# Second attention of a fused encoder: V held in strips with the weights streamed, and main scores as pairs of 64-row half products

**Profile.** One profiled execution on the slowest core, in us unless ns is written; L12 is line 12 of the kernel. 1 busy time (PEld: TensorE's weight loads), 2 busy tenths in 40 slices (PEclk: granted clock), 3 DMA queues, 4 the chain that ended last, 5 costly groups with the idle time before them and its releaser, 6 DMA issues.

```text
span 1247.8 us, 22340 instructions
## 1 busy us (share of the span) xinstructions
PE 1066.6 (85%) x7200; PEld 881.0 (71%) x7200; DVE 677.3 (54%) x1577; ACT 417.8 (33%) x868; POOL 367.7 (29%) x238
## 2 busy tenths in 40 slices
PE   5489979887199999999999994978999999875765
PEld 4368867776178888888888882546878888764634
DVE  0366636666734444444444445975566766545555
ACT  0245555663022222222222212444344444343313
POOL 0000000222461460661506005507444544312104
PEclk8799989998599999999999997998798999786977
DMA  6411144331264414323300003520100011020243
GB/s 240 141 43 47 45 151 138 103 102 35 93 179 153 144 40 144 103 85 140 131 26 31 27 17 110 165 86 26 26 25 25 26 29 28 11 81 14 72 153 123
DMA packets 68699, 104.84 MB, mean 84 GB/s; under 512 B 15141, under 2 KB 53637, under 8 KB 66285
## 3 DMA queue, kind: packets, MB, share of 16 engines
q1 hardware_dynamic: 44941, 52.13, 13.8%
q0 software_dynamic: 5904, 34.61, 7.8%
q10 hardware_dynamic: 17776, 17.04, 4.0%
HBM read 74.60 MB, written 30.41 MB: 84 GB/s over the span
## 4 chain that ended last, share of the span: by engine, by line
PE 66%; DVE 15%; issue 8%; DMA 5%; ACT 4%; POOL 1%; SPq 0%; DVEq 0%; ACTq 0%; POOLq 0%
PE psum L1717 19%; PE psum L1732 10%; PE psum L1573 6%; PE psum L1853 5%; PE psum L1830 4%; PE psum L1725 3%; PE psum L1637 2%; DMA work<-in_patches 2%; PE psum L1843 1%; PE psum L1540 1%; PE psum L1928 1%; PE psum L1877 1%; PE psum L1855 1%; PE psum L1876 1%; PE psum L1976 1%
## 5 line engine op out<-in xcount | busy, mean ns | idle before, releaser
L1221 DVE TENSOR_TENSOR work<-work,psum 128x512 f32<-128x512 f32 x86 | 59.1, 687 | 218.8 <-ACT work L719 218.8
L1717 PE MATMUL psum<-w_high,xT_high 128*128 x344 | 139.5, 406 | 1.1 <-DVE xT_low L1215 1.1
L1717 PE MATMUL psum<-w_low,xT_high 128*128 x344 | 135.2, 393 | 0.0
L1717 PE MATMUL psum<-w_high,xT_low 128*128 x344 | 134.8, 392 | 0.0
L719 ACT ACTIVATE work<-psum 128x512 f32<-128x512 f32 x86 | 51.4, 598 | 207.2 <-PE psum L1717 207.2
L1732 PE MATMUL psum<-w_high,hidT_high 128*128 x344 | 103.6, 301 | 0.6 <-DVE hidT_low L1228 0.6
L1732 PE MATMUL psum<-w_high,hidT_low 128*128 x344 | 96.1, 279 | 0.0
L1732 PE MATMUL psum<-w_low,hidT_high 128*128 x344 | 96.0, 279 | 0.0
L518 POOL TENSOR_TENSOR w_low<-big,w_high 128x6144 fp32r<-128x6144 f32 x7 | 94.2, 13457 | 0.6
L516 POOL CAST w_high<-big 128x6144 fp32r<-128x6144 f32 x7 | 37.3, 5322 | 188.2 <-PE psum L1732 177.3
L1830 PE MATMUL psum<-wexp,work 128*128 128x282 f32 x256 | 83.4, 454 | 7.9 <-POOL wexp L543 7.7
(11 more groups left out here) (287 smaller groups left out, 2341.8 us busy)
## 6 DMA issues: line engine op xcount, KB each, us to landing
big<-in_w_gu POOLq DMA_DIRECT2D x7, 2048.0 KB, 9.0
work<-v_scratch SPq DMA_DIRECT2D x32, 256.0 KB
big<-in_w_down POOLq DMA_DIRECT2D x7, 1024.0 KB, 11.3
work<-slot_in_scratch SPq DMA_DIRECT2D x43, 128.0 KB, 2.0
slot_out_scratch<-work ACTq DMA_DIRECT2D x43, 128.0 KB, 1.7
v_scratch<-work SPq DMA_DIRECT2D x18, 256.0 KB, 2.0
work<-in_rope SPq DMA_DIRECT2D x18, 192.0 KB, 2.4
work<-in_patches SPq DMA_DIRECT2D x8, 384.0 KB, 4.5
```

The costliest lines, as they stand in the source:

```text
L1221: nc.vector.tensor_tensor(hid[:, s, :], sil[:, s, :], psum[:, 2 * s + 1, :], ALU.mult).then_inc(S("hid_ready"), 1)
L1717: m = nc.tensor.matmul(psum[:, 2 * half + a, :], f32r(x_[:, s, k, :]), f32r(w_[:, ds(at + k * 2 * F + a * F + half * 512, 512)]), start=(k ...
```

**Starting point.**

| | before |
|---|---|
| time, median of 3 runs | 1245.07 us |
| profiled execution, its own time | 1249.64 us |
| its span | 1247.8 us |
| PE busy (share of span) | 1066.6 us (85%) |
| DVE busy | 677.3 us (54%) |
| ACT busy | 417.8 us (33%) |
| POOL busy | 367.7 us (29%) |
| mean granted TensorE clock | 0.912 |
| stretch 862 to 1095 us (second attention): PE / DVE / ACT / POOL busy of 233 us | 219.35 / 141.66 / 95.44 / 103.40 us |
| granted clock in that stretch | 0.88 |

**Task.**

```python
def _L1_attn_ref(x, wq, wk, wv, wo_w, wo_b):
    ...
    Q = _apply_rope(jnp.einsum('bsd,ed->bse', x, wq), cos, sin)
    K = _apply_rope(jnp.einsum('bsd,ed->bse', x, wk), cos, sin)
    V = jnp.einsum('bsd,ed->bse', x, wv)
    Q = Q.reshape(B, S, HEADS, DIM_K).transpose(0, 2, 1, 3)
    ...
    scores = jnp.einsum('bhqd,bhkd->bhqk', Q, K) / math.sqrt(DIM_K)
    weights = jax.nn.softmax(scores, axis=-1)
    out = jnp.einsum('bhqk,bhkd->bhqd', weights, V)
    out = out.transpose(0, 2, 1, 3).reshape(B, S, D)
    return jnp.einsum('bsd,ed->bse', out, wo_w) + wo_b
```

**Patch.** Keys are spread to two heads for each 64-row half instead of eight heads for 128 rows; a unit's two score products each contract over 64 rows, one on the upper and one on the lower half of the array. So a unit now holds other heads, and the columns of V's weights and the rows of the output projection are permuted on the way in (`by_unit`). For the values, V with its ones column (17 columns) is the held operand, at column 0, 32, 64 or 96 of the array, and the transposed weights stream (128 columns); the result is the transposed output, which ScalarE copies to `vT`, and four products with strips of the identity (`select1`) bring it to the former layout, where the keys 128 to 140 are added as before. Bank numbers, semaphore counts and the order of some steps on ACT and DVE follow.

```diff
@@ -254,7 +254,9 @@
         rb = view(work, 1824, 2, 2, P)
         qkr = view(work, 2336, 2, 4, P)
 
-        kblk = view(wexp, 0, 2, 2, HG, SEQ)
+        kblk = view(wexp, 0, 2, 2, HG // 2, SEQ)
+        quarter = view(wexp, 2256, HG // 2)
+        unit_mask = view(wexp, 2264, HG)
         vraw = view(wexp, 4512, 2, 2 * HG * V1)
         vdiag = view(wexp, 5056, 2, 2, HG, V1)
         qblk = view(wexp, 5600, 2, 2, RQ)
@@ -273,6 +275,8 @@
         wTr = view(big, 8608, 2, 2, P)
         q1 = view(work, 3360, 2, 2, P)
         v1m = view(work, 3924, 2, H1, V1)
+        vT = view(work, 0, 4, P)
+        strips = ident.rearrange("p (c d) -> p c d", c=4)[:, :, 0:V1]
         a1m = view(work, 5012, 2, H1, DH1)
         max1 = view(work, 6036, 2, 4)
         rs1 = view(work, 6052, H1)
@@ -529,6 +533,7 @@
                 for k in range(2):
                     nc.gpsimd.indirect_dma_start(yg[:, k, t, :], None, ys_d, bass.IndirectOffsetOnAxis(ys_slot[:, t, k:k + 1], 0)).then_inc(S(f"xs_st{t % RING}"), 16)
 
+            pool.wait_ge(S("dve_did"), DID["v1_ones"])
             pool.wait_ge(S("qkT1_ready"), TILES + 2)
             nc.gpsimd.memset(vraw, 0.0).then_inc(S("pool_did"), 1)
             with pool.Fori(0, IMAGES // 2) as i:
@@ -537,12 +542,12 @@
                     pool.wait_ge(S("sr_ps"), b + 1)
                     nc.gpsimd.tensor_copy(q1[:, s, :, :], qkT1.rearrange("p c (n i) -> p c n i", i=IMAGES)[:, 0:2, 0:P, ds(b, 1)].rearrange("p c n o -> p c (n o)"))
                     for g in range(2):
-                        nc.gpsimd.tensor_tensor(kblk[:, s, g, :, :], image_columns(qkT1, 2 + g, 0, SEQ, b).unsqueeze(1).to_broadcast([P, HG, SEQ]),
-                                                headmask.unsqueeze(2).to_broadcast([P, HG, SEQ]), ALU.mult)
+                        nc.gpsimd.tensor_tensor(kblk[:, s, g, :, :], image_columns(qkT1, 2 + g, 0, SEQ, b).unsqueeze(1).to_broadcast([P, HG // 2, SEQ]),
+                                                quarter.unsqueeze(2).to_broadcast([P, HG // 2, SEQ]), ALU.mult)
                     for g in range(2):
                         m = nc.gpsimd.tensor_tensor(qblk[:, s, g, :].rearrange("p (h i) -> p h i", h=HG),
                                                     image_columns(qkT1, g, P, SEQ, b).unsqueeze(1).to_broadcast([P, HG, REST]),
-                                                    headmask.unsqueeze(2).to_broadcast([P, HG, REST]), ALU.mult)
+                                                    unit_mask.unsqueeze(2).to_broadcast([P, HG, REST]), ALU.mult)
                     m.then_inc(S("q1_ready"), 1)
                     pool.wait_ge(S(f"v1_ld{s}"), 32 * (i + 1))
                     pool.wait_ge(S("pv1_ps"), b + 1)
@@ -798,14 +803,19 @@
                 w = wts[:, s, u // 2, (u % 2) * UNIT:(u % 2 + 1) * UNIT]
                 nc.scalar.activation(w, w, ACT.Exp, scale=DH1 ** -0.5).then_inc(S("p1_ready"), 1)
 
-            def keep_wT(b, s, n):
-
-                act.wait_ge(S("wT_ps"), 5 * b + n + 1)
+            def keep_wT(b, s, n, first=False):
+
+                act.wait_ge(S("wT_ps"), n + 1 if first else 6 * b + n + (n > 0))
+                bank = 4 + (n if first else (n == 0) + (n > 0) * n) % 2
                 if n < 4:
-                    m = nc.scalar.activation(wT[:, s, 4 * n:4 * n + 4, :], psum[:, 4 + (5 * s + n) % 2, :].rearrange("p (h i) -> p h i", h=4), ACT.Copy)
+                    m = nc.scalar.activation(wT[:, s, 4 * n:4 * n + 4, :], psum[:, bank, :].rearrange("p (h i) -> p h i", h=4), ACT.Copy)
                 else:
-                    m = nc.scalar.activation(wTr[0:RQ, s, :, :], psum[0:RQ, 4 + (5 * s + n) % 2, 0:2 * P].rearrange("p (g i) -> p g i", g=2), ACT.Copy)
+                    m = nc.scalar.activation(wTr[0:RQ, s, :, :], psum[0:RQ, bank, 0:2 * P].rearrange("p (g i) -> p g i", g=2), ACT.Copy)
                 m.then_inc(S("wT_ready"), 1)
+
+            def keep_vT(b):
+                act.wait_ge(S("wT_ps"), 6 * b + 1)
+                nc.scalar.activation(vT, psum[:, 4, :].rearrange("p (c i) -> p c i", c=4), ACT.Copy).then_inc(S("wT_ready"), 1)
 
             def exp_rest(b):
                 act.wait_ge(S("mr_ready"), b + 1)
@@ -831,21 +841,23 @@
 
             def image1_act(b, s, first=False, last=False):
                 exp1(b, s, 1)
-                keep_wT(b, s, 0)
+                keep_wT(b, s, 0, first)
                 if not first:
                     store_rest(b - 1, 1 - s)
                 exp1(b, s, 2)
-                keep_wT(b, s, 1)
+                if not first:
+                    keep_vT(b)
+                keep_wT(b, s, 1, first)
+                exp1(b, s, 3)
+                exp_rest(b)
                 if not first:
                     store_main(b - 1, 1 - s)
-                exp1(b, s, 3)
-                exp_rest(b)
-                keep_wT(b, s, 2)
+                keep_wT(b, s, 2, first)
                 if not last:
                     exp1(b + 1, 1 - s, 0)
                 keep_wrT(b)
-                keep_wT(b, s, 3)
-                keep_wT(b, s, 4)
+                keep_wT(b, s, 3, first)
+                keep_wT(b, s, 4, first)
 
             exp1(0, 0, 0)
             image1_act(0, 0, first=True)
@@ -853,6 +865,8 @@
                 image1_act(2 * i + 1, 1)
                 image1_act(2 * i + 2, 0)
             image1_act(IMAGES - 1, 1, last=True)
+            act.wait_ge(S("wT_ps"), 6 * IMAGES)
+            nc.scalar.activation(vT, psum[:, 5, :].rearrange("p (c i) -> p c i", c=4), ACT.Copy).then_inc(S("wT_ready"), 1)
             store_rest(IMAGES - 1, 1)
             store_main(IMAGES - 1, 1)
 
@@ -1271,6 +1285,8 @@
             for s in range(2):
                 m = nc.vector.memset(vst1[:, s, :, DH1:V1], 1.0)
             step(m)
+            step(nc.vector.tensor_tensor(quarter, headmask[:, 0:HG // 2], headmask[:, HG // 2:HG], ALU.add))
+            step(nc.vector.tensor_copy(unit_mask.rearrange("p (u a h) -> p u a h", u=2, a=2), headmask.rearrange("p (a u h) -> p u a h", a=2, u=2)))
             dve.sem_inc(S("dve_did"), 1)
             dve.sem_inc(S("qkr_ready"), 2)
             combine_tile(1)
@@ -1342,10 +1358,10 @@
             def image1_dve(b, s, turn, first=False, last=False):
 
                 less_max(b, s, 2)
+                less_max(b, s, 3)
+                max_rest(b)
                 if not first:
                     divide_main(b - 1, 1 - s, turn if s else turn - 1)
-                less_max(b, s, 3)
-                max_rest(b)
                 if not last:
                     less_max(b + 1, 1 - s, 0)
                     less_max(b + 1, 1 - s, 1)
@@ -1826,17 +1842,17 @@
                     pe.wait_ge(S("q1_ready"), b + 1)
                 pe.wait_ge(S("s1_read"), 4 * b + u + 1)
                 for r in range(2):
-                    lo = 4 * (u % 2) + 2 * r
-                    m = nc.tensor.matmul(psum[:, 2 * (u % 2) + r, 0:2 * SEQ], q1[:, s, u // 2, :],
-                                         kblk[:, s, u // 2, lo:lo + 2, :].rearrange("p h j -> p (h j)"), start=True, stop=True)
+                    half = slice(64 * r, 64 * r + 64)
+                    m = nc.tensor.matmul(psum[:, 2 * (u % 2) + r, 0:2 * SEQ], q1[half, s, u // 2, :],
+                                         kblk[half, s, u // 2, 2 * (u % 2):2 * (u % 2) + 2, :].rearrange("p h j -> p (h j)"), start=True, stop=True)
                 m.then_inc(S("s1_ps"), 1)
 
-            def transpose1(b, s, n):
+            def transpose1(b, s, n, first=False):
 
                 if n < 4:
                     pe.wait_ge(S("p1_ready"), 4 * b + n + 1)
-                pe.wait_ge(S("wT_ready"), 5 * b + n + 1)
-                bank = 4 + (5 * s + n) % 2
+                pe.wait_ge(S("wT_ready"), n + 1 if first else 6 * b + n + (n > 0))
+                bank = 4 + (n if first else (n == 0) + (n > 0) * n) % 2
                 if n < 4:
                     for hd in range(4):
                         at = FIRST_AT[n % 2] + hd * P
@@ -1846,11 +1862,17 @@
                         m = nc.tensor.transpose(psum[0:RQ, bank, g * P:(g + 1) * P], wts[:, s, g, LAST_AT[0]:LAST_AT[0] + RQ], ident)
                 m.then_inc(S("wT_ps"), 1)
 
-            def values1(b, s):
-                pe.wait_ge(S("wT_ready"), 5 * b + 7)
+            def values1(s, bank):
+                for hd in range(H1):
+                    c, quad = hd % 4, hd // 4
+                    m = nc.tensor.matmul(psum[KR * c:KR * c + V1, bank, quad * P:(quad + 1) * P], v1m[:, s, hd, :], wT[:, s, hd, :], start=True, stop=True)
+                m.then_inc(S("wT_ps"), 1)
+
+            def select1(b, s):
                 pe.wait_ge(S("vdiag_ready"), b + 1)
-                for hd in range(H1):
-                    nc.tensor.matmul(psum[:, 6, hd * V1:(hd + 1) * V1], wT[:, s, hd, :], v1m[:, s, hd, :], start=(hd == 0), stop=False, skip_group_check=True)
+                for quad in range(4):
```

(28 more changed lines are left out.)

**Outcome.** Change in run time: -1.2%.

The changed kernel takes 1233.38 us (median of 9 runs, 1223.51 to 1239.16) against 1247.31 us before (median of 9, 1238.44 to 1265.26). The ratio is 0.9881, 95% interval 0.9845 to 0.9918: 1.2% faster, 14 us by the medians, where 28 us were forecast.

A forecast was written before the change was run, and what follows sets the result against it. TensorE was taken to limit the second attention before the change. Images 1.5 us shorter give 24 us over 16, plus 2.6 us at the start and about 1 us at the tail: 1245 less 28, 1217 us, range 1200 to 1234.

The forecast's parts named there:

- PE work thus falls by 3.7 us an image: Second attention: TensorE's work in each image was to fall by 3.7 us through shorter score and value products.
- Scores: Second attention: a unit's two products go from 1.15 to 0.6 us, 2.0 us less an image over four units.
- Values: Second attention: 3.5 us of products become about 0.9 us plus 0.9 us of selecting products, 1.7 us less an image.
- Shortening the image by 1.5 us: Second attention: each image shortens by 1.5 us rather than 3.7 us because TensorE waits twice; 24 us over 16 images.
- that walk: Second attention: adding row durations from selection and copy to vT through the rest steps, giving an image 1.5 us shorter.
- the loop through VectorE and ScalarE sets the pace: Second attention after the change: steps on these two engines, not TensorE, limit the image, which shortens by 1.5 us.
- The 15.1 us between two images' values: Second attention before the change: values of neighbouring images start 15.1 us apart, and nearly all 16 images run so.
- a lower clock as the way to lose: Second attention: idling TensorE gets two thirds of the clock, 10 us of work takes 15, near 1262 us; slower by over 2% 0.04.
- Start and tail: Second attention: first image's key blocks, two steps of 2.64 us, halve for 2.6 us; the end is about 1 us shorter.

The follow-up runs named there:

- the halves alone: Kernel before the change with only the paired 64-row score products, key blocks halved and heads permuted; values as before: 1245.76 us, ratio 0.9937.
- the strips alone: Kernel before the change with only V held, weights streamed, copy to vT, selection and their step order; scores 128 rows high: 1256.6 us, ratio 1.0038.

**Why the prediction was half right.**

**Direction right, size wrong.** Forecast were 1217 us, 28 us less than before, with a range of 1200 to 1234 us on a kernel before of 1245 us. Measured were 1233.38 us against 1247.31 us: 14 us less, ratio 0.9881 (0.9845 to 0.9918).

**The main cause of the outcome.** The two parts do take work from TensorE, but four fifths of it come back as waits, above all one: the selection waits for ScalarE's copy to vT, 1.14 us in a full-clock image, 1.25 us as the mean of 14. ScalarE issues that copy behind the exponential of unit 2, which the copy does not need. With the copy moved ahead of that exponential and of the store, and nothing else changed, the wait is gone and the kernel takes 1206.65 us, ratio 0.9617 (0.9545 to 0.9689), against 0.9881 without the move. With the copy there and a longer wait (1.95 us) put back at the same place by one semaphore count, it takes 1249.23 us, ratio 1.0007. Both ways, the wait decides whether the change pays.

**The step that failed: "PE work thus falls by 3.7 us an image".** By the starts of its pieces in full-clock images, it fell by 2.3 us (busy time says 2.0 us):

- Scores: predicted 2.0 us less, measured 1.25 us. I took 1.15 us for a unit from one reading, where three of four units took 0.95 to 0.98 us, and 0.6 us after, where it takes 0.68 us. (1.15 less 0.6 is 0.55 us, so that reading would even have given 2.2 us.)
- Values: predicted 1.7 us less, measured 1.55 us: 3.49 us became 0.99 us of strips and 0.95 us of selection. This term was good, and the strips of the first attention were a sound source for it.
- Not priced: full-height products beside halves and strips, about 0.5 us an image. The transposes between a halved unit and the strips hold TensorE for 0.59 us instead of 0.43 us. With the halves alone this is 0.49 us, with the strips alone 0.53 us, so about 0.06 us come from the halves before and 0.10 us from the strips behind. The rest scores and the rest transposes, each with a halved unit behind it, take 0.1 us more each; with the strips alone they take 0.94 and 0.41 us, as before the change.

Behind a halved unit the weight loads can be seen to wait: those of the main transposes idle "until issue" 23.4 us in 48 places of the 14 images, 26.9 us with the halves alone, and 1.7 us before the change. The Trainium skill (TensorE: Matmul & The Clock Gate, section "Part 3: Packing small matmuls — row/col tiling") says that weight loads overlap running matmuls only where the row groups differ. A 128-row transpose behind two 64-row products shares rows with both, and these rows agree with it; before the change, though, 128-row loads did overlap 128-row products (the load of the transposes began at 967.62 us, 0.24 us ahead of them and with the scores still running), which that sentence alone would not lead one to expect.

**The waits were sized nearly right.** Shortening the image by 1.5 us where work fell by 3.7 us meant 2.2 us of new waits. Measured are 1.8 us: 1.3 us before the selection (start to start; the profile's own record is 1.14 us) and 0.5 us before the rest values. Work of 2.3 us less, waits of 1.8 us more: 0.5 us, which is the full-clock image, 13.37 to 12.91 us. So the waits were there, and with the work mis-sized they left a third of the 1.5 us. I had left out 1.54 us of store issue on ScalarE in that walk; moving the store alone behind the copy gave 1230.93 us (ratio 0.9894), no clear gain, so this omission was not the error.

**The reason given for the waits was wrong in part.** The forecast says that the loop through VectorE and ScalarE sets the pace. With one copy moved ahead on ScalarE, and the same steps on both engines, a full-clock image takes 11.6 us instead of 12.9 us. So these engines do not hold the image at 12.9 us; the order on ScalarE does.

**The base was read from a stretch with a slow part.** The 15.1 us between two images' values, taken as the pace of nearly all 16, hold a score unit of 1.90 us where others take 0.97 us; the granted clock of that image was 0.89. Before the change a full-clock image takes 13.3 to 13.5 us, and the mean of 14 is 14.64 us.

**What the full-clock image does not hold is the clock.** The mean image fell by 0.97 us, not 0.5 us. Lower-clock stretches added 1.3 us to the mean image before and 0.8 us after, although the granted clock fell from 0.91 to 0.87: before, an image with such stretches took up to 16.6 us, after, at most 14.25 us. Likely a slow stretch costs less where TensorE waits anyway; that was not tried. The forecast named a lower clock as the way to lose, near 1262 us at two thirds of the clock (how 1262 follows from its 15 us of work is not given), and put no term for it in the sum. Here it is, in windows around one selection of the changed kernel, which began at 945.64 us after a wait of 1.27 us:

```profile
945.00:946.50 1.50, 0.86 (x8) 0.86 (x8) 0.85 (x3) 1.50 (x4) 0.00 (x0) 1.00 0.00 0
946.50:950.50 4.00, 4.00 (x20) 2.96 (x19) 1.77 (x5) 0.96 (x5) 0.00 (x0) 0.57 0.20 60
950.50:958.13 7.63, 7.05 (x71) 4.36 (x69) 5.97 (x14) 3.86 (x9) 4.69 (x6) 1.00 0.07 20
```

In windows of 0.5 us, 11 of the 14 selections are followed within 2.5 us by a fall to the lower level (1.2 GHz of 2.4), for 3.5 to 7 us each time. With the copy moved ahead, none of 14 images has a fall. With the longer wait put back, all have. So here the wait is paid twice, once as idle time and once as clock: removing it gave 18 us of shorter full-clock images and 11 us that go with the clock.

The Trainium skill (TensorE: Matmul & The Clock Gate, section "HAM oscillation — how this bites in real kernels") describes the like for a loop that waits for a DMA transfer: the wait sends TensorE's clock back to the half rate, so that the next work starts slow, on every pass. The runs with and without the wait agree in kind, though the wait here is a shorter one, for a copy on ScalarE. No simple rule comes out of the runs. With waits of 0.84 us (rest scores put ahead of the selection) and 1.04 us (store moved alone) four of 14 images had a fall, but with the strips alone a wait of 1.79 us went with falls in only seven. And seven of the 14 images before the change had one with TensorE busy 97% of the time; what makes those is open.

**The parts do not add.** The halves alone give a ratio of 0.9937, the strips alone 1.0038, together 0.9881. The strips alone take work from TensorE too (busy 11.97 us in a full-clock image, 13.05 us before), but their wait for the copy hangs on VectorE, which GpSimd's 5.25 us key product holds up by 1.3 us; the halves cut that product to 2.8 us. That the halves help the strips through GpSimd is read from the traces of the two kernels, not tried by itself.

**Start and tail.** 2.6 us were forecast for the start and 2.5 us measured. About 1 us was forecast for the end; measured are 4.0 us (5.8 us in the tail, less 1.8 us in the last image). More than half of the 5.8 us is luck of the two profiled executions: the old value products of the last image ran at the lower clock there, 7.01 us instead of 3.5 us.

**What to carry to other kernels.**

When one product is split in two with a copy by another engine between, place that copy in the other engine's order where its input is ready, not where it fits the text: here this one move was worth 27 us, twice the gain of the change itself. Price a shorter matmul together with the products beside it, and take the unit from several readings at full clock. And a wait of about 1 us on TensorE, once in a 13 us loop, may cost more than itself, because the granted clock may fall behind it: in the runs here it fell in four to 14 of 14 images.

**What the hardware did that I had not expected.**

- A 1.95 us wait in each image raised the image from 11.58 to 15.40 us, through a granted clock of 0.74 and 0.82 where it had been 1.00.
- Paired halves alone, with TensorE 97% busy as before, ran at a granted clock of 0.85 against 0.91. Over all eight kernels, neither the busy share of TensorE nor the length of the wait orders the clocks: busy 93% with the copy moved ahead gave 1.00, busy 97% before the change 0.91, busy 85% with the strips alone 0.93. The cause is open.
- GpSimd holds VectorE up for microseconds. In the last image of the changed kernel (timeline):

```profile
1045.76 9.92 POOL L557 TENSOR_TENSOR h<-h,rowv 128x4608 f32<-128x4608 f32 x1
...
1051.51 4.23 DVE L1356 TENSOR_TENSOR wexp<-wexp 104x32 f32<-104x32 f32 x1
...
1058.48 1.97 PE L1874 MATMUL psum<-const,work 128*128 128x68 f32 x8 [4.87 <-ACT work L818]
```

A step of 0.19 us takes 4.23 us and ends 0.06 us after GpSimd's, and the selection then waits 4.87 us; before the change the same step took 5.37 us while TensorE had 3.5 us of value products to do. The Trainium skill (SBUF — State Buffer, section "SBUF: two separate sides") says that a GpSimd operation that reads SBUF and a VectorE operation with two SBUF inputs lock each other out for a whole instruction; the trace agrees, and moving this bias addition out of the last image was not tried.
